# Fourteen instead of twelve shared-expert blocks beside the sends, and a fetch in ten batches of five tiles

**Trace summary.** One profiled execution on the slowest core, in us unless ns is written; L12 is line 12 of the kernel. 1 busy time (PEld: TensorE's weight loads), 2 busy tenths in 40 slices (PEclk: granted clock), 3 DMA queues, 4 the chain that ended last, 5 costly groups with the idle time before them and its releaser, 6 DMA issues. The chain is left out here.

```text
span 6267.7 us, 117890 instructions
## 1 busy us (share of the span) xinstructions
PE 4876.1 (78%) x26233; PEld 3082.6 (49%) x26234; DVE 2365.8 (38%) x7290; ACT 901.6 (14%) x2478; POOL 3669.1 (59%) x3615
## 2 busy tenths in 40 slices
PE   1402488888588896898986988869889787999998
PEld 0201344555345443454443544434445466888887
DVE  5843745545433334333343333343333531000012
ACT  1610000000200002000021000020000232222222
POOL 2888876767577775777766777757777232000014
PEclk9995599999699997999987999969999888999999
DMA  6263266666566665666656666656666441111113
GB/s 230 0 74 10 25 180 177 179 178 181 153 184 189 192 186 163 187 186 194 186 158 188 186 191 188 188 162 188 194 184 190 140 164 51 60 50 60 49 54 93
DMA packets 461800, 907.25 MB, mean 145 GB/s; under 512 B 157441, under 2 KB 284190, under 8 KB 449134
## 3 DMA queue, kind: packets, MB, share of 16 engines
q0 software_dynamic: 250192, 627.20, 36.9%
q1 hardware_dynamic: 157630, 147.03, 7.5%
q10 hardware_dynamic: 53856, 131.73, 6.2%
HBM read 779.74 MB, written 125.94 MB: 144 GB/s over the span
## 5 line engine op out<-in xcount | busy, mean ns | idle before, releaser
L1060 POOL DMA_INDIRECT sets<-rows,index x2960 | 2801.8, 947 | 1061.8 <-issue 914.3
L1516 PE MATMUL bank<-sets,row_out 128*128 x3280 | 1290.3, 425 | 558.9 <-SPq L1012 441.9
L1565 PE MATMUL bank<-resid,arena 128*128 128x512 bf16 x3920 | 1309.1, 380 | 0.0
L1567 PE MATMUL bank<-sets,arena 128*128 128x256 bf16 x3920 | 1069.8, 273 | 0.0
L1517 PE MATMUL bank<-sets,row_out 128*128 x3280 | 981.4, 299 | 0.0
L1243 DVE TENSOR_SCALAR row_out<-arena,neg_base 128x128 bf16 x2640 | 725.8, 340 | 607.1 <-issue 408.5
L1516 PEld LDWEIGHTS bank<-sets,row_out 128*128 x3280 | 346.6, 106 | 1013.8 <-issue 778.9
L2045 PE MATMUL bank<-sets,arena 128*128 128x256 f32 x2480 | 646.7, 388 | 18.5 <-ACT arena L2061 14.5
L376 POOL DMA_INDIRECT dense<-one,sets x320 | 541.1, 1691 | 199.4 <-issue 96.7
L1565 PEld LDWEIGHTS bank<-resid,arena 128*128 128x128 bf16 x3920 | 383.7, 98 | 519.8 <-issue 105.3
L1089 ACT ACTIVATE index<-arena x740 | 152.3, 206 | 3234.6 <-PE bank L1517 2059.7
(11 more groups left out here) (334 smaller groups left out, 4497.1 us busy)
## 6 DMA issues: line engine op xcount, KB each, us to landing
arena<-dense ACTq DMA_DIRECT2D x80, 1184.0 KB, 6.1
sets<-rows,index POOLq DMA_INDIRECT x2960
arena<-dense ACTq DMA_DIRECT2D x81, 384.0 KB
rows<-resid SPq DMA_DIRECT2D x56, 512.0 KB, 3.0
expert_out<-arena SPq DMA_DIRECT2D x109, 256.0 KB, 2.2
dense<-feat_t SPq DMA_DIRECT2D x16, 1568.2 KB, 46.1
rows<-sets SPq DMA_DIRECT2D x56, 256.0 KB, 3.4
arena<-expert_in SPq DMA_DIRECT2D x54, 256.0 KB, 2.7
```

Of the source, the lines that this page charges most:

```text
L1060: pool.indirect_dma_start(got0_words[:, j, 0:W0 // 2] if first else got[:, j, :], None, rows0 if first else rows, bass.IndirectOffsetOnAxi ...
L1516: pe.matmul(to, ones, rows_here[:, ds(from_here + j * wide, 2 * D)], start=start, stop=False)
L1565: pe.matmul(bank[:, 5, 0:2 * D], dense_in_sb[:, u * P:(u + 1) * P], high_parts[:, u, :], start=u == 0, stop=False)
L1567: mm = pe.matmul(bank[:, 5, D:2 * D], dense_in_sb[:, u * P:(u + 1) * P], low_parts[:, u, :], start=False, stop=u == NT - 1)
```

**Starting point.**

| | us |
|---|---|
| median of 3 runs | 6277.48 |
| lowest and highest | 6275.57, 6286.02 |
| the profiled execution's own time | 6269.45 |
| its span | 6267.7 |
| TensorE matmuls busy in the span | 4876.1 (78%) |
| VectorE | 2365.8 (38%) |
| ScalarE | 901.6 (14%) |
| GpSimd | 3669.1 (59%) |
| mean granted TensorE clock | 0.892 |

**Reference program.**

```python
    def _L0_ffn_ref(x, Wr, W1s, b1s, W2s, b2s, W1p, b1p, W2p, b2p):
        B, S, D, F, E, K = (8, 128, 256, 1024, 8, 2)
        gelu = lambda t: jax.nn.gelu(t, approximate=False)
        shared = gelu(x @ W1s + b1s) @ W2s + b2s
        rw = jax.nn.softmax(x @ Wr, axis=-1)
        topw, topi = jax.lax.top_k(rw, K)
        topw = topw / jnp.sum(topw, axis=-1, keepdims=True)
        mask = jnp.sum(jax.nn.one_hot(topi, E, dtype=topw.dtype) * topw[..., None], axis=-2)
        h = gelu(jnp.einsum('bsd,edf->bsef', x, W1p) + b1p)
        priv = jnp.einsum('bsef,efd->bsed', h, W2p) + b2p
        routed = jnp.einsum('bsed,bse->bsd', priv, mask)
        return shared + routed
    x = x + _L0_gnn_ref(_layernorm(x, axis=-1), ...)
    x = x + _L0_ffn_ref(_layernorm(x, axis=-1)[None], ...)[0]
```

**Change tried.** Blocks 12 and 13 of the shared expert move from the fetch stage to the send stage. The fetch stage's transfers read their indices where the routing left them, `slot_of`, so that the index copies of ScalarE and their semaphore go. They are issued in ten batches of five tiles (four in the last) into two sets of five tile buffers, which lie in the space of expert weights that are no longer used; a batch from the third on waits until the one before the previous has been added. VectorE adds a batch behind each shared block. GpSimd's and VectorE's loops are partly written out.

```diff
-        fetched = row_out
+        fetched = sets[:, 0:2 * 5 * 2 * D].rearrange("p (s w d) -> p s w d", w=2, d=D)
...
-        NS1 = NS // 2
-        assert NS1 == NT // 4 and NS == 2 * NS1
+        NS1 = NS // 2 + 2
+        FT = 5
+        NF = NS - NS1
...
                 prepare(NT - 1, 0, 32 * (NT // 4))
+                for b in range(NT // 4, NS1):
+                    take_shared(dve, b, TB)
...
             @block.gpsimd
             def _(pool):
-                def fetch(t, u, i, p):
-                    pool.wait_ge(fetch_ready, t + 1)
-                    wait_past(pool, added, i * 4)
-                    gated(pool)
-                    for w in range(2):
-                        pool.indirect_dma_start(
-                            fetched[:, w, u, :], None, expert_out,
-                            bass.IndirectOffsetOnAxis(ap=fetch_at[:, u, w:w + 1], axis=0)).then_inc(fetched_in[u], 16)
-
-                fours(pool, fetch)
+                for i in range(NF):
+                    if i >= 2:
+                        pool.wait_ge(added, (i - 1) * FT)
+                    for t in range(i * FT, min(i * FT + FT, NT)):
+                        for w in range(2):
+                            pool.indirect_dma_start(
+                                fetched[:, t % (2 * FT), w, :], None, expert_out,
+                                bass.IndirectOffsetOnAxis(ap=tile(slot_of, t)[:, w:w + 1], axis=0))\
+                                .then_inc(fetched_in[i % 2], 16)
 
             @block.scalar
             def _(act):
-                def indices(t, u, i):
-                    wait_past(act, fetched_in[u], i * 32)
-                    act.activation(fetch_at[:, u, :], tile(slot_of, t), ACT.Copy).then_inc(fetch_ready, 1)
-
-                def four(i):
-                    for u in range(4):
-                        indices(i * 4 + u, u, i)
-                    shared.scalar(act, i + NS1, shared_bias, TB)
-
-                loop(act, NT // 4, four)
-                indices(NT - 1, 0, NT // 4)
+                with act.Fori(NS1, NS) as b:
+                    shared.scalar(act, b, shared_bias, TB)
                 shared.scalar(act, NS, shared_bias, 1)
 
             @block.vector
             def _(dve):
...
-                def four(i):
+                def five(i, h, v):
                     take_shared(dve, i + NS1, TB)
                     dve.wait_ge(shared.sums_taken, i + NS1 + 2)
-                    for u in range(4):
-                        add(i * 4 + u, u, i)
-
-                loop(dve, NT // 4, four)
+                    dve.wait_ge(fetched_in[h], v * (32 * FT) + 32 * FT)
+                    for u in range(FT):
+                        add(i * FT + u, h * FT + u)
+
+                with dve.Fori(0, NF // 2 - 1) as v:
+                    for h in range(2):
+                        five(v * 2 + h, h, v)
+                five(NF - 2, 0, NF // 2 - 1)
+                take_shared(dve, NS - 1, TB)
+                dve.wait_ge(shared.sums_taken, NS + 1)
+                dve.wait_ge(fetched_in[1], 32 * (FT * (NF // 2 - 1) + NT - (NF - 1) * FT))
+                for t in range((NF - 1) * FT, NT - 1):
+                    add(t, t % (2 * FT))
                 take_shared(dve, NS, 1)
                 dve.wait_ge(shared.sums_taken, NS + 2)
-                add(NT - 1, 0, NT // 4)
+                add(NT - 1, (NT - 1) % (2 * FT))
```

More of the change, by code:

```diff
@@ L2065, in build @@
         NS = NT // TB
-        NS1 = NS // 2
-        assert NS1 == NT // 4 and NS == 2 * NS1
+        NS1 = NS // 2 + 2
+        FT = 5
+        NF = NS - NS1
+        assert NT // 4 < NS1 and (NF - 1) * FT < NT - 1 < NF * FT and NF % 2 == 0
+        assert all((i * FT + FT - 1) // TB <= NS1 + i for i in range(NF - 1)) and (NT - 2) // TB <= NS - 1
         def shared_bias(c):
@@ L2276, in _ @@
                         .then_inc(expert_done, 1))
-        fetch_at = send_at
-        fetch_ready = sem("fetch_ready")
-        fetched_in = [sem(f"fetched_in{u}") for u in range(4)]
+        fetched_in = [sem(f"fetched_in{h}") for h in range(2)]
         half_added = sem("half_added")
@@ L2338, in _, with add @@
             def _(dve):
-                def add(t, u, i):
-                    dve.wait_ge(fetched_in[u], i * 32 + 32)
+                def add(t, slot):
                     for w in range(2):
-                        dve.scalar_tensor_tensor(tile(resid, t), fetched[:, w, u, :], tile(weight_of, t)[:, w:w + 1],
+                        dve.scalar_tensor_tensor(tile(resid, t), fetched[:, slot, w, :], tile(weight_of, t)[:, w:w + 1],
                                                  tile(resid, t), ALU.mult, ALU.add)\
```

**After the run.** The kernel now needs 0.88% less time.

| | before | changed |
|---|---|---|
| median us | 6276.52 (4 runs) | 6226.34 (4 runs) |
| lowest to highest | 6272.24 to 6286.02 | 6218.55 to 6232.83 |
| the profiled execution's own time | 6269.45 | 6232.83 |
| its span | 6267.7 | 6230.1 |

The ratio is 0.9912, with a 95% interval of 0.9900 to 0.9923: 50 us less. The forecast was 6220 us, between 6210 and 6234.

The account below looks back on a forecast made before the run. With ScalarE's index copies gone, only TensorE was to bound the fetch stage's blocks: 203 - 150 = 53 us, plus 2.3 at the end and 2 for the clock, about 57 us less; most likely 6220 us, between 6210 and 6234.

Parts of the forecast that it names:

- The load of the routed stage stays where it was: End of send stage: two more blocks fit in TensorE's idle time, ending about 5250.1 us, load within 1 us of before.
- A warmer clock for the routed stage, 2 us: Start of routed stage: TensorE busy up to the boundary, so higher clock rather than a granted 0.5, worth 2 us.
- TensorE's shared blocks in the fetch stage, 150 us instead of 203: Fetch stage: only TensorE holds the blocks; ten blocks and the short one take 4 + 138.5 + 7.5 = 150 us.
- the slow start: Start of the fetch stage: about 4 us beyond full-clock block time, kept as a term of the 150 us.
- The end, 2.3 us less: Kernel end: the last two fetches will long have landed, so VectorE's 2.30 us wait for them goes.
- The whole, 57 us less: Whole kernel: 53 us from the fetch stage, 2.3 at the end and 2 for the clock, about 57 us less.
- The strongest way to be wrong, no overlap between the two sets at 20.4 us a block: Fetch stage: fetch, landing and additions in line, 204 us for ten blocks, about 6281 us; within 0.2% had chance 0.02.

**Why the prediction was right.**

**The main cause.** The 58 us come in two near halves: ScalarE no longer holds TensorE in the fetch stage (27.3 us with nothing but the copies taken out), and two blocks run where TensorE had been idle (27.6 us, once there are ten buffers). In the fetch stage ScalarE stood in front of TensorE. It had to copy each tile's indices before the GELUs of a shared block, and each copy waited until the transfer that read the index buffer before had landed. The timeline of the kernel before has the last two of a block's four copies so:

```profile
6119.01 0.20 ACT L2326 ACTIVATE send_at<-slot_of 128x2 int32 x1 [2.30 <-DMA row_out<-expert_out,send_at]
...
6121.48 0.20 ACT L2326 ACTIVATE send_at<-slot_of 128x2 int32 x1 [2.27 <-DMA row_out<-expert_out,send_at]
...
6121.65 0.84 ACT L2061 ACTIVATE arena<-bank,bias 128x256 f32<-128x256 f32 x2
```

Each is 0.20 us of work behind more than 2 us of waiting, the GELUs (L2061) come after them, and TensorE stood idle 3.03 us until 6122.25. The waits of the stage have this five times, 14.5 us in all:

```profile
PE bank L2045 <- ACT arena L2061: 14.5, 5, 3.1
```

So not every block was held: the additions behind the blocks lie 18.0 to 20.2 us apart in five cases and about 13.9 in the others, which is a block at full clock. A held block lost its 3 us of idle time and 1 to 3 us more, because TensorE ran at the lower clock after it. Over the stage the granted clock was 0.93, against 0.99 in the changed kernel.

The fetch stage, from its first matmul to the end of the span, took 212.3 us before and 153.9 us in the changed kernel. Three parts of the change each take one bound away, and what each gives alone doesn't add up to the whole:

| from the fetch stage's first matmul to the end, us | twelve blocks beside the sends | fourteen |
|---|---|---|
| copies on ScalarE, four buffers | 212.3 | 205.3 |
| indices in place, four buffers | 185.0 | 184.4 |
| copies on ScalarE, ten buffers | not run | 154.4 |
| indices in place, ten buffers | 181.5 | 153.9 |

Along one way through this table, reading the indices in place took 27.3 us off, the ten buffers 3.4 and the two blocks hidden beside the sends 27.6: these are the 58.3 us. The first of them is ScalarE's wait, and ten buffers take it away as well, since with them the copies could stay (154.4). Moving two blocks alone is worth 7.0 us, and 0.5 us with the indices in place, because then the four buffers set the pace: eight transfers, the landing and the addition take 13.4 us for four tiles, as long as TensorE's block of 13.85 us, and nine tiles are left when TensorE is done. With ten buffers the same move is worth 27.6 us, two blocks of 13.85.

**The load of the routed stage stays where it was: right.** I had read that TensorE idled 32.7 us at the end of the send stage and that two blocks would end just before the load. From the first shared block's matmuls to the load it took 204.4 us before and 204.7 with fourteen blocks. With twelve blocks put back it took 204.9, and the fetch stage grew by 27.6 us. The room is used up: the last addition ends 1.5 us ahead of the load, so that a fifteenth block of 13.85 us should not be hidden (it was not tried). What fills the last of this room in the kernel before is not known: GpSimd's last issue ends at 5238.3 us and the DMA engines move nothing from 5244 us on, yet the load leaves at 5252.2.

**A warmer clock for the routed stage, 2 us: wrong.** I had expected that a TensorE busy up to the boundary would start the routed stage at the higher clock. It is idle for only 4.9 us there now, but the clock still falls. By windows of the changed kernel, ahead of the boundary, in the gap, in the first transposes and the first four microseconds of matmuls, and behind them:

```profile
5262.00:5270.40 8.40, 8.40 (x39) 7.00 (x38) 0.00 (x0) 2.19 (x5) 0.00 (x0) 1.00 0.02 6
5270.40:5275.30 4.90, 0.01 (x1) 0.00 (x0) 0.76 (x2) 0.00 (x0) 0.00 (x0) 0.94 0.16 54
5275.30:5277.40 2.10, 1.12 (x4) 0.72 (x4) 0.69 (x1) 0.00 (x0) 0.00 (x0) 0.50 0.00 0
5277.40:5281.40 4.00, 3.90 (x9) 3.19 (x10) 0.00 (x0) 0.47 (x1) 0.00 (x0) 0.50 0.23 66
5281.40:5285.40 4.00, 4.00 (x19) 3.47 (x19) 0.00 (x0) 1.27 (x3) 0.00 (x0) 0.98 0.00 0
```

It is 1.00, mostly still high in the gap, 0.50 (1.2 GHz) when work comes back, and 0.98 four microseconds later. Before, after 32.7 us of idleness, the same four microseconds had 0.50 as well. The routed stage took 803.3 us before and 803.5 after; its length alone would not decide it, as it lay between 800.1 and 803.5 us in the eight traces, but it was in none of the five with fourteen blocks shorter than 802.8. The Trainium skill says in "TensorE: Matmul & The Clock Gate", Part 1, that the clock follows how busy the engine has been recently; the trace agrees, and it adds that an idle time of 4.9 us at a barrier was here as dear as one of 32.7 us.

**TensorE's shared blocks in the fetch stage, 150 us instead of 203: right.** It was 148.1 us from the first matmul to the last addition of a shared block. The 1.9 us between are the slow start, for which I had put 4: the first block's addition came 15.9 us after the first matmul, 2.1 over a block's 13.85 (16.8 and 2.9 when the kernel was run again). I named ScalarE's wait as the cause, and that stands alone: with only the copies taken out, four buffers and twelve blocks kept, it fell from 202.9 to 175.9 us and the kernel to 6246.85 us. The refinement is that the copy itself costs nothing that shows. Put back with ten buffers, where it waits for a batch that landed long before, it left the stage within 0.5 us of the changed kernel's (154.4 us) and the time at 6218.58 us.

**The end, 2.3 us less: 3.5 measured.** I took off VectorE's 2.30 us wait for the last fetch. What follows the last shared addition went from 9.4 to 5.8 us. The wait is gone; the other 1.3 us lie behind VectorE's last addition, from which the end of the span was 5.7 us away before and 4.4 now, and why is not shown.

**The whole, 57 us less: from the send stage on it was 57.9, by the medians 50.2.** That 57.9 is so near to 57 is in part luck: the 2 us of the clock did not come, and the shorter start and the end gave 3 us that I had not counted on. In a second series of five runs the kernel took 6221.99 us, 51.0 less than the kernel before beside it. The part ahead of the send stage, which the diff does not touch, took between 5047.8 and 5068.0 us in the eight traces of this study, 5068.0 and 5057.2 in the two of the changed kernel. That the change makes this part longer by some 7 us is not excluded: both series of medians are short by that much, and the four traces with ten buffers (5057.2 to 5068.0) lie above the four with four (5047.8 to 5056.6). It has no single place: of the 2960 gathers ahead of the send stage the first starts 3.6 us later in the changed kernel's trace than in that of the kernel before, the 1481st 12.5 and the last 20.3 us. Against a cost of the change stand the medians of one series on one chip: taking from each what its own trace shows from the send stage on, and the 2 us between a profiled execution's time and its span, leaves 5055 us for the kernel before (25 runs), 5056 for four buffers with only the copies gone and again with only the blocks moved (10 runs each), 5056 for ten buffers with twelve blocks (10 runs) and 5054 for ten buffers with the copies put back (4 runs), whose median was 58.3 us below the kernel before. It stays open.

**The strongest way to be wrong, no overlap between the two sets at 20.4 us a block, did not come.** (Its 6281 us does not follow from its terms: 204 us for ten blocks, 4 for the start and 7.5 for the short block are 12.5 over 203, and with 4.3 us off for the end and the clock that is about 6286.) VectorE never waited for a transfer in the changed kernel's fetch stage, and GpSimd waited only 4.9 us in all for additions. A batch was out and landed before its turn.

In the trace of the kernel before a fetch landed 2.7 us after the start of its issue (median; 2.9 at most). In the four traces with ten buffers the median was 2.8 us and the latest landing 3.4 to 4.2 us, as far as the traces tell it. The Trainium skill puts a fixed cost of about 2 us on a transfer issued by GpSimd and lays most of it on the completion ("DMA: Bandwidth & Descriptors", Anatomy of one DMA); the 2.7 us here do not contradict it, and no run here splits them.

**What to carry to other kernels.**

An engine that feeds the busiest one should not stand in its own queue behind a wait for a transfer: look in the chain for an instruction whose work is 0.2 us and whose wait is 2 to 3, and either take it out or make what it waits for two rounds old. Before moving work out of a stage, ask what paces the stage without it: here taking two blocks of 13.85 us out of the stage was worth 0.5 or 7.0 us while only four tile buffers, which turn over in 13.4 us, were there to follow, and 27.6 us when ten let TensorE set the pace. Compare by the touched stages of the traces as well as by the median, when the untouched part scatters by a good share of the effect: here it lay within 20 us, and the effect was 58.

**What the runs showed of the hardware.**

- An idle time of 4.9 us of TensorE at a stage boundary brought the granted clock from 1.00 to 0.50 for the first six microseconds of the next stage (5275.3 to 5281.4 us), as one of 32.7 us did.
- The same untouched code, 5.05 ms of it, took between 5047.8 and 5068.0 us in eight traces, 0.4%, while the touched stages repeated within 1 us between the two traces of the changed kernel.
- From the end of the last send's issue (5238.3 us before) to the next stage's first load (5252.2) it was 13.9 us, and 13.9 again with fourteen blocks (5258.8 to 5272.7). In all eight traces it was 13.7 to 13.9 us, whether TensorE's last matmul ended about 30 us ahead of the load or 2: the boundary followed GpSimd's last send and not TensorE's stream. In the kernel before no transfer ran in the last 8 us of it.
